# The lower bound on a squared norm: a shifted Relu on ScalarE, or a maximum against a constant on VectorE

### What does this kernel compute?

```python
def l2norm(t):
    return t / jnp.maximum(jnp.linalg.norm(t, axis=-1, keepdims=True), 1e-12)

def attn_layer(x, Wqkv, qs, ksc, Wo):
    qkv = x @ Wqkv
    q, k, v = jnp.split(qkv, 3, -1)          # 16 heads of 64 each
    q = l2norm(q) * qs
    k = l2norm(k) * ksc
    q = q * cos * scale + rotate_half(q) * sin * scale
    k = k * cos * inv + rotate_half(k) * sin * inv
    out = local_attention(q, k, v)
    return out @ Wo

for i in range(6):
    x = attn_layer(shift_tokens(x), Wqkv[i], q_scale[i], k_scale[i], Wo[i]) + x
    x = ffn_layer(shift_tokens(x), ...) + x
```

### What was edited?

The sums of squares go into every other value of a new buffer `bounded`, whose other values hold the smallest squared norm, set once by GpSimd. VectorE takes the maximum of each pair into `norm`, after waiting for its own two sums. ScalarE's Relu is dropped, and the logarithm no longer adds a constant. The semaphore that starts ScalarE's part is now `s.bound`; waits on `s.root` count two steps in place of three, and waits on `s.clear` one memset more.

```diff
--- before.py
+++ after.py
@@ -1092,6 +1092,7 @@
         tab = t.tab
         square = sb("square", [P, LH, LD])
         norm = sb("norm", [P, 3, LH])
+        bounded = sb("bounded", [P, LH, 2])
         qn = sb("qn", [P, 2, LH, LD])
         cosine = sb("cosine", [P, 2, LH, LD])
         sine = sb("sine", [P, LH, LD])
@@ -1185,6 +1186,7 @@
                 e.memset(V[:, 2, :], 0.0).then_inc(s.clear, 1)
                 e.memset(wT[:, :, :, :], 0.0).then_inc(s.clear, 1)
                 e.memset(means[:, :], 1.0 / P).then_inc(s.clear, 1)
+                e.memset(bounded[:, :, :], NORM_MIN ** 2).then_inc(s.clear, 1)
                 e.memset(qT[:, :, :, :, :, :], 0.0).then_inc(s.clear, 1)
 
                 def rotate(l, T, i):
@@ -1451,7 +1453,7 @@
                 for i in range(3):
                     for b in range(2):
                         project(0, 0, i, b)
-                e.wait_ge(s.clear, 4)
+                e.wait_ge(s.clear, 5)
                 e.wait_ge(s.seen, 16)
                 with e.Fori(0, DEPTH - 1) as l:
                     attend(l)
@@ -1475,11 +1477,9 @@
 
                 def inverse_norms(l, T, i):
                     n = (l * NT + T) * 2 + i
-                    e.wait_ge(s.total, START + 2 * n + 2)
-                    e.activation(norm[:, 1, :], norm[:, 0, :], ACT.Relu, bias=const[:, 4:5]).then_inc(s.root, 1)
-                    e.wait_ge(s.root, 3 * n + 1)
-                    e.activation(norm[:, 1, :], norm[:, 1, :], ACT.Ln, bias=const[:, 0:1], scale=LN_RANGE).then_inc(s.root, 1)
-                    e.wait_ge(s.root, 3 * n + 2)
+                    e.wait_ge(s.bound, n + 1)
+                    e.activation(norm[:, 1, :], norm[:, 0, :], ACT.Ln, bias=const[:, 0:1], scale=LN_RANGE).then_inc(s.root, 1)
+                    e.wait_ge(s.root, 2 * n + 1)
                     e.activation(norm[:, 2, :], norm[:, 1, :], ACT.Exp, bias=const[:, 1:2], scale=-0.5).then_inc(s.root, 1)
 
                 def store_values(l, T):
@@ -1604,7 +1604,7 @@
                     for b in range(2):
                         squares(0, 0, i, b)
                     inverse_norms(0, 0, i)
-                e.wait_ge(s.clear, 5)
+                e.wait_ge(s.clear, 6)
                 store_values(0, 0)
                 with e.Fori(0, DEPTH - 1) as l:
                     e.preload_act_table_set(LN_EXP)
@@ -1624,11 +1624,13 @@
                     for b in range(2):
                         heads = slice(HALF * b, HALF * (b + 1))
                         e.wait_ge(s.square, 2 * n + b + 1)
-                        e.tensor_reduce(norm[:, 0, heads], square[:, heads, :], AX.X, ALU.add).then_inc(s.total, 1)
+                        e.tensor_reduce(bounded[:, heads, 0], square[:, heads, :], AX.X, ALU.add).then_inc(s.total, 1)
+                    e.wait_ge(s.total, START + 2 * n + 2)
+                    e.tensor_reduce(norm[:, 0, :], bounded[:, :, :], AX.X, ALU.max).then_inc(s.bound, 1)
 
                 def normalise(l, T, i):
                     n = (l * NT + T) * 2 + i
-                    e.wait_ge(s.root, 3 * n + 3)
+                    e.wait_ge(s.root, 2 * n + 2)
                     if T:
                         e.wait_ge(s.rotated, START + (n - 2) * 3 + (2 if i else 3))
                     else:
@@ -1785,7 +1787,7 @@
                     if following:
                         add_rotated(l + 1, 0)
 
-                e.wait_ge(s.clear, 3)
+                e.wait_ge(s.clear, 5)
                 for i in range(2):
                     sum_squares(0, 0, i)
                     normalise(0, 0, i)
@@ -1828,9 +1830,8 @@
     seen0 = seen & ((i[:, None] >= 2 * WIN) | (key >= WIN))
     low = lambda m: np.where(m, 0.0, -1e30)
     mask_c = np.stack([np.tile(low(seen), (1, 8)), np.tile(np.concatenate([low(seen0), low(seen)], 1), (1, 4))], 1)
-    const = np.zeros((P, 5), np.float32)
-    const[:, 4] = -NORM_MIN ** 2
-    const[:, 0], const[:, 1], const[:, 2] = NORM_MIN ** 2 * LN_RANGE, 0.5 * np.log(LN_RANGE), EPS
+    const = np.zeros((P, 4), np.float32)
+    const[:, 0], const[:, 1], const[:, 2] = 0.0, 0.5 * np.log(LN_RANGE), EPS
     const[:, 3] = growth[i % LD] ** (CH // (WIN // 2))
     return {
         "c_base": base, "c_mask_c": mask_c.astype(bf16), "c_const": const,
@@ -1858,7 +1859,7 @@
         t.XS = t.early[:, 0:N]
         t.w_qkv = t.early[:, N:N + 3 * INNER]
         t.scales = t.early[:, N + 3 * INNER:N + 3 * INNER + 4 * LD].rearrange("p (i d) -> p i d", i=4)
-        t.const = t.early[:, N + 3 * INNER + 4 * LD:N + 3 * INNER + 4 * LD + 5]
+        t.const = t.early[:, N + 3 * INNER + 4 * LD:N + 3 * INNER + 4 * LD + 4]
         t.ps = outer.enter_context(nc.psum_tensor("ps", [P, 8, CH], F32))
         d.rope_cos, d.rope_sin, d.ones = a["c_cos"], a["c_sin"], a["c_ones"]
         d.pieces = nc.dram_tensor("pieces", [2, 3, P, N], BF16).ap()
```

### Where does the old version spend its time?

One profiled execution on the slowest core, in us unless ns is written; L12 is line 12 of the kernel. 1 busy time (PEld: TensorE's weight loads), 2 busy tenths in 40 slices (PEclk: granted clock), 3 DMA queues, 4 the chain that ended last, 5 costly groups with the idle time before them and its releaser, 6 DMA issues. The chain is left out here.

```text
span 3253.8 us, 74307 instructions
## 1 busy us (share of the span) xinstructions
PE 2848.9 (88%) x29181; PEld 1572.1 (48%) x29181; DVE 2627.8 (81%) x3842; ACT 2196.9 (68%) x3490; POOL 1374.2 (42%) x818
## 2 busy tenths in 40 slices
PE   3999888888878888869988998899899889988998
PEld 1233233332333333346755764666366646755774
DVE  4999888888477788559978996898699879978995
ACT  2377677677745656758856885787488758866884
POOL 0200532425224210056645663666366636645661
PEclk7799999999978989989999999999999999999999
DMA  3200001010000030011111111111011101111110
GB/s 114 62 1 2 2 8 31 8 31 1 21 18 2 8 77 2 2 37 34 39 43 34 34 40 40 36 41 55 14 45 36 55 21 41 34 48 34 34 40 20
DMA packets 62990, 101.14 MB, mean 31 GB/s; under 512 B 20450, under 2 KB 45216, under 8 KB 61472
## 3 DMA queue, kind: packets, MB, share of 16 engines
q1 hardware_dynamic: 62636, 96.26, 10.6%
HBM read 38.30 MB, written 7.34 MB: 14 GB/s over the span
## 5 line engine op out<-in xcount | busy, mean ns | idle before, releaser
L905 DVE TENSOR_REDUCE a_part<-ps 128x1 f32<-128x512 f32 (+3 forms) x1664 | 988.2, 652 | 214.0 <-PE ps L583 205.9
L881 ACT ACTIVATE a_Pb<-ps 128x1024 f32<-128x1024 f32 (+3 forms) x832 | 762.2, 974 | 368.9 <-PE ps L752 367.0
L1260 PE MATMUL ps<-early 128*128 128x512 f32 x1152 | 562.6, 623 | 99.3 <-DVE l_qn L1638 71.0
L1197 POOL TENSOR_TENSOR l_sine<-l_qn,stack 128x512 f32<-128x512 f32 x192 | 344.5, 1794 | 252.4 <-DVE l_qn L1638 244.9
L1221 POOL TENSOR_TENSOR l_weights<-l_weights,l_rcp 128x1024 f32<-128x1024 f32 x96 | 182.6, 1902 | 476.0 <-DVE l_rcp L1675 476.0
L583 PE MATMUL ps<-stack,a_QS 48*128 48x512 bf16 x1024 | 303.8, 408 | 70.0 <-DMA a_QS<-pieces 32.2
L1260 PEld LDWEIGHTS ps<-early 128*128 128x128 f32 x1152 | 206.2, 193 | 328.1 <-issue 153.8
L1627 DVE TENSOR_REDUCE l_norm<-l_square 128x8 f32<-128x512 f32 x384 | 252.4, 678 | 105.2 <-ACT l_square L1473 91.8
L1473 ACT ACTIVATE l_square<-ps 128x512 f32<-128x512 f32 x384 | 228.4, 597 | 105.1 <-PE ps L1260 100.8
L1638 DVE TENSOR_TENSOR l_qn<-ps,l_norm 128x512 f32<-128x512 f32 x384 | 246.4, 683 | 63.8 <-ACT l_norm L1483 59.3
L1646 DVE TENSOR_TENSOR l_cosine<-l_qn,stack 128x1024 f32<-128x1024 f32 x192 | 279.9, 1458 | 4.1
(11 more groups left out here) (217 smaller groups left out, 5138.6 us busy)
## 6 DMA issues: line engine op xcount, KB each, us to landing
l_V_earlier<-l_V SPq DMA_DIRECT2D x96, 384.0 KB, 3.5
l_V_earlier<-l_V SPq DMA_DIRECT2D x96, 128.0 KB, 3.3
early<-in_L_ffn_Wqkv_dram SPq DMA_DIRECT2D x6, 1536.0 KB, 8.5
a_QS<-pieces SPq DMA_DIRECT2D x96, 64.0 KB
pieces<-a_piece SPq DMA_DIRECT2D x6, 512.0 KB, 2.6
pieces<-early SPq DMA_DIRECT2D x12, 256.0 KB, 2.8
a_KS<-pieces SPq DMA_DIRECT2D x48, 64.0 KB
l_w_o<-in_L_ffn_Wo_dram SPq DMA_DIRECT2D x6, 512.0 KB, 4.0
```

The source lines that it names most:

```text
L881: e.activation(Pb[:, n % 2, 2 * p:2 * p + 2, lo:CH], ps[:, 2 * p:2 * p + 2, lo:CH], ACT.Exp)\
L905: e.tensor_reduce(part[:, u % 2, column(h, qt), b:b + 1], bank[:, 0:width], AX.X, ALU.max)\
L1197: e.tensor_tensor(sine[:, :, 0:ROT], swap[:, :, ROT:LD], table[:, :, 0:ROT], ALU.mult).then_inc(s.rotated, 1)
L1260: e.matmul(ps[:, (V_BANK[T] if i == 2 else 0) + b, :], XS[:, T * P:(T + 1) * P], w_qkv[:, at:at + CH], start=True, stop=True).then_inc(s.v ...
```

### How long did it take before?

| | value |
|---|---|
| time, median of 3 (lowest to highest) | 3263.06 us (3255.55 to 3266.04) |
| profiled execution: time, span | 3255.55 us, 3253.8 us |
| busy over the span: PE, DVE, ACT, POOL | 88%, 81%, 68%, 42% |
| the six layers in the profile | from about 1405 us to the end |
| `L1479` ACT, `L1481` ACT, `L1483` ACT (the three steps of an inverse norm) | 192 each, 304, 307 and 308 ns |
| `L1627` DVE (sums of squares), `L1638` DVE (scaling by the inverse norm) | 384 each, 678 and 683 ns |

### What did the forecast say?

The prediction took VectorE and TensorE, taking turns in the last six layers' attention loop, as the path: 21 us lost on the queries, about 2 us back at layers' starts, sum 19 on 3263, so 3282 us, range 3268 to 3292.

### What happened to the run time?

New time over old: 1.0058, so slower.

The kernel after the change takes 3279.97 us (median of 6, 3274.66 to 3284.13), against 3261.98 us before (median of 6, 3255.55 to 3266.04): a ratio of 1.0058, 95% interval 1.0044 to 1.0074, 14 to 24 us slower. Two more executions of the changed kernel are not among the six: the profiled one, its fastest, at 3261.48 us, and one of 3285.62 us; over all eight the median is the same. The profiled span is only 5.9 us over that of before, 3253.8 us, so the stretches have to be compared one by one.

What follows compares the result with a forecast made beforehand.

Steps and rivals of the forecast that it cites:

- 21 us lost on the queries' path: Attention loop of the last six layers: 14 tiles x 6 layers x 0.25 us lands on the path, 21 us.
- 2 us gained at the layers' starts: The three norms at a layer's start were to give back about 2 us.
- the main step: Queries' norm in a steady tile: VectorE works without a wait, so the added 0.25 us lands whole on the path.
- 0.25 us a tile for 84 tiles: VectorE's added reduction of 32 values, bounded by a 0.27 us reciprocal step, taken as 0.25 us, 14 tiles x 6 layers.
- The step that failed: Queries' path: ScalarE's norm is long ready at VectorE's scaling, so its saved step is worth nothing; 0.25 us lands whole.
- their gain small and mostly beside TensorE's work: Keys' norm, which VectorE waits for (59.3 us in all): 0.30 less 0.25 us, a small gain mostly beside TensorE's work.
- 0.30 less 0.25 us each: Prices per norm: ScalarE's dropped step saves 0.30 us, VectorE's added reduction costs 0.25 us.

### Why the prediction came out at the right time, and which steps of it missed

The prediction was 3282 us, from 21 us lost on the queries' path less 2 us gained at the layers' starts; the measured time is 3279.97 us. Direction and size hold, and so does the main step. The sum behind it does not hold term by term, and that its total fits is in part luck.

1. **The main cause: the queries' maximum lengthens VectorE's unbroken run.** The prediction said that the maximum lands whole on the path for the queries, since VectorE works without a wait from their sums of squares to the scaling that frees TensorE's banks. With the maximum on the queries alone and the waits' count not lowered to two, the step from tile to tile went from 15.33 to 15.54 us in the first five layers and from 15.16 to 15.38 us in the last, and the kernel took 3283.1 us against 3263.55 us. With the maximum on the keys alone the steps stayed at 15.32 and 15.16 us and the kernel took 3259.15 us, no change that can be measured. So the whole loss of the steady tiles comes from the queries. With the whole change the steps are 15.44 and 15.38 us, shorter in the loop than with the queries' maximum alone for the reason under 3.

2. **The size was a little too large.** The prediction took 0.25 us a tile for 84 tiles, 21 us. The operation takes 186 ns and puts off what follows by 0.22 us; it shows in 13 steps a layer, 78 and not 84, and one of these was already 15.7 us in the loop's layers before. With the maximum on the queries alone the layers' steps together grew by 15.0 us, and with it on both and the waits counting three a norm by 15.5 us. The Trainium skill, VectorE: DVE Perf Modes, section on the TRN2 errata, gives an fp32 `tensor_tensor` add of N values (N + 151) cycles at 0.96 GHz, measured at 512 and 2048 values; taken over to this reduction of 32 values, that would be an estimate of 191 ns, and the trace has 186.

3. **The step that failed: that nothing on the queries' path gets shorter, so that the maximum's price lands there whole.** The prediction put what the dropped Relu saves on that path at nothing. The Relu's 304 ns on ScalarE are indeed worth nothing there: with no bound at all the last layer stayed at 15.16 us a tile. But the change also makes the semaphore count two steps a norm and not three, and that is on the path. In the five layers of the loop the wait's value is made from registers, and with a count of three VectorE's queue holds one more register instruction, 46 to 53 ns, between the reciprocal and the scaling. The kernel before with only the count changed to two, all its arithmetic kept, went from 15.33 to 15.22 us a tile; the changed kernel with the count put back to three went from 15.44 to 15.55 us; the last layer, whose waits are constants, moved in neither. The reciprocal before is the row

```profile
1764.01 0.25 DVE L1675 RECIPROCAL l_rcp<-l_total 128x16 f32<-128x16 f32 x1
```

and the scaling starts at 1764.24, 0.23 us later, where it is 0.17 us (1759.77 to 1759.94) after the change. The other 0.04 us of the 0.10 lie between the scaling's start and TensorE's restart, 0.74 us before and 0.70 us after; the first half of the scaling is that much shorter when it starts sooner, and what lengthens it was not isolated. Over the layers' steps the lower count is worth 6.7 us, taken from the changed kernel with either count. The net loss of the steady tiles is 15.5 - 6.7 = 8.8 us. The Trainium skill, Advanced Engine Details and Errata, section Sequencer Loop, says that further engine instructions can be queued while a control instruction runs; here the register instruction was not hidden behind the reciprocal, which takes 0.25 us.

4. **The keys.** The prediction called their gain small and mostly beside TensorE's work. It is none: the scaling's wait for the norm (0.44 us a tile) went, and the next wait, for the queries' squares, grew from 0.67 to 0.78 us.

5. **The layers' starts.** The prediction took 2 us back there, though three norms a layer at its own prices, 0.30 less 0.25 us each, would be 0.9 us. The traces show no gain: the five stretches from one layer's last softmax sums to the next one's first are 406.3 us together before and 410.9 us after, and single ones at a granted clock of 0.96 took 81.70 and 81.80 us before and 81.92 us after. Leaving out the bound altogether made them 7.0 us shorter together, and 79.62 and 79.83 us at 0.96, so the bound does cost time there; that the maximum costs there about what the Relu did is read from these few stretches and was not tested apart.

6. **What the steps do not hold.** They account for 8.8 of the 18 us between the timed medians, whose interval begins at 14 us. The stretches between the layers add 4.6 us in the profiled pair. They were 410.0 to 412.4 us in all four profiled kernels with the queries' maximum, and 406.3 and 406.7 us in the kernel before and the one with only its count changed, so some of this may belong to the change; with the change on the keys alone they were 409.1 us. The remaining 4.6 us were not traced to a line. The stages ahead of the layers, whose code is the same, alone differ by up to 13 us among the eight profiles. A part seems to go with TensorE's granted clock outside the steady tiles, which all ran at 1.00 (of full speed, 2.4 GHz). The mean clock of the runs of the kernel before that were made beside the experiments was 0.950 to 0.957; that of the changed kernel's timed runs 0.948 to 0.952. At 0.951 and 0.952 the kernel before took 3263.6 to 3271.6 us (8 runs, median 3269.7) and the changed one 3277.3 and 3274.7 us, 6 us more; but these were not runs side by side. Within a layer's change-over, 0.92 in place of 0.96 or 0.98 goes with 1.8 to 3.4 us more. Whether the change lowers the clock stays open: the kernel before with the waits' count changed alone ran at 0.946 to 0.952 too, and the one with Relu and maximum together, the slowest of all, at 0.953 to 0.956. So the prediction came within 2 us by luck as well as by its main step: the maximum cost 15.5 us and not 21, 6.7 us that it had not seen came off, no gain showed at the layers' starts, and about 9 us that it did not have, half of them untraced, made up for it.

### What carries over to other kernels?

An operation moved from an engine with slack to one that runs without a wait costs its time where that engine's run ends in a release of the bottleneck, once per release; beside the bottleneck's work it cost nothing here. Try the two uses apart, since an average over both hides it. When an edit changes how often a semaphore is raised, it can change the register instructions that its waits need in a loop; here one fewer of them, just ahead of the operation that frees the bottleneck, gave back nearly half of what the visible operation cost (6.7 of 15.5 us). Compare tile steps of the traces, in and out of the loop, before the medians: they repeat within 0.01 us, where single executions of the kernel before lay between 3250.1 and 3272.4 us.

### What did the runs show of the hardware that was not expected?

- A wait in the loop took 57 to 71 ns on VectorE's queue as a register instruction, and 21 ns as a plain wait in the last layer; with a semaphore that counts three steps a norm a second register instruction of 46 to 53 ns stood ahead of it, and with two none did. Which other counts need one was not tested.
- The same tile took 15.33 us in the loop and 15.16 us in the last layer of the kernel before, with the same arithmetic. With one register instruction fewer ahead of the scaling it was 15.22 us in the loop; the 0.06 us that are left were not traced.
- A stretch of some 82 us between two layers took 80.2 us at a mean granted clock of 0.98, 81.7 us at 0.96 and 83.6 us at 0.92, within one execution of the kernel before.
